# A convolution on pair features: TensorE's first pass as a loop over eight tiles, with the sums taken out every four tiles

### What is the reference?

```python
PARTITIONS = _partitions()          # the 15 set partitions of (i0, i1, o0, o1)

def _conv_ref(X, weights, bias):    # one basis einsum per partition, over N = 2048
    Y = None
    for i, blocks in enumerate(PARTITIONS):
        Yi = _basis_apply(X, weights[i], blocks, eye_n, ones_n)
        Y = Yi if Y is None else Y + Yi
    return Y + jnp.sum(bias)

def _gn(v, G=8, eps=1e-5):
    B_, C_, H_, W_ = v.shape
    g = v.reshape(B_, G, C_ // G, H_, W_)
    m = jnp.mean(g, axis=(2, 3, 4), keepdims=True)
    s = jnp.var(g, axis=(2, 3, 4), keepdims=True)
    return ((g - m) / jnp.sqrt(s + eps)).reshape(v.shape)

x = x + _conv_ref(_gn(x), L0_conv_weights, L0_conv_bias)
x = x + _conv_ref(_gn(x), L1_conv_weights, L1_conv_bias)
x = x + _conv_ref(_gn(x), L2_conv_weights, L2_conv_bias)
x = x + _conv_ref(_gn(x), L3_conv_weights, L3_conv_bias)
```

### What does the change do?

- The order of the tiles pairs a column block with its complement, so that any four tiles in succession (a quad) come from at most two row ranges.
- Two mark columns of each chunk replace the one column of ones: of the marks, the one that belongs to the tile's row range within its quad holds ones. A tile grows from 16 x 129 to 16 x 132 words in each partition. The elements of the two chunks of a group of four rows now alternate in a tile, so that TensorE reads them with a stride of two.
- There are eight slots instead of four. The buffers of the strips shrink from 17 to 13 strips ahead of the slots, and the slots hold eight strips instead of four in the second pass.
- PSUM gathers a quad instead of a row range, so that ScalarE copies it out 68 times instead of 32 times, marks included, and GpSimd adds the products and, in one or two further additions, the row sums.
- TensorE's instructions for the tiles from the ninth on are one loop whose body is eight tiles.
- The loads of the weights come before the first tile, and the 13 small loads of the matrices move from the tile queue to ScalarE's queue, one for each quad from the sixth on.

```diff
@@ -16,13 +16,14 @@
 CHUNKS = RANGE // WROWS
 REGIONS = CHUNKS // COLS
 BANK_REGIONS = 4
-SUMS = 20
-TWO = 2 * WIDE + 1
-VW = CHUNKS // 2 * TWO
+MARKS = 2
+FOUR = PAIR * SUB + MARKS * COLS
+VW = RANGE // SUB * FOUR
+QUAD = 4
+V_SLOTS = 2 * QUAD
 ROWS = 6 * CH
 FEATS = 5 * CH
 EPS = 1e-5
-V_SLOTS = 4
 U_, V_, E_, B_, P_, Q_ = (slice(CH * k, CH * k + CH) for k in range(6))
 
 
@@ -32,7 +33,20 @@
 
 def pair_tiles(n):
 
-    return [(r, J) for r in range(n // RANGE) for J in range(r * RANGE // BLK, n // BLK)]
+
+    nb = n // BLK
+    out = []
+    for J in range(nb // 2 + 1):
+        for e in range(2):
+            for first in (J, nb - J) if 0 < J < nb // 2 else (J,):
+                out += [(2 * first + e, k) for k in range(first, nb)]
+    return out
+
+
+def quads(n):
+
+    tiles = pair_tiles(n)
+    return [list(dict.fromkeys(r for r, _ in tiles[t:t + QUAD])) for t in range(0, len(tiles), QUAD)]
 
 
 def strips(n):
@@ -51,20 +65,19 @@
     x = x[0]
     xt = np.ascontiguousarray(x.transpose(0, 2, 1))
     tiles = pair_tiles(n)
-    v = np.zeros((len(tiles), BLK, CHUNKS // 2, TWO), np.float32)
-    v[:, :, :, WIDE] = 1.0
+    v = np.zeros((len(tiles), BLK, RANGE // SUB, FOUR), np.float32)
     row, col = np.arange(RANGE)[:, None], np.arange(BLK)[None]
     for t, (r, J) in enumerate(tiles):
+        at = PAIR * SUB + COLS * quads(n)[t // QUAD].index(r)
+        v[t, :, :, at:at + COLS] = 1.0
         rows, cols = slice(r * RANGE, (r + 1) * RANGE), slice(J * BLK, (J + 1) * BLK)
         for h, a in enumerate((x, xt)):
             blk = a[:, rows, cols]
             if r * RANGE // BLK == J:
                 i, j = row + r * RANGE, col + J * BLK
                 blk = np.where((i <= j if h == 0 else i < j)[None], blk, np.float32(0))
-            blk = blk.reshape(CH, CHUNKS // 2, 2, WROWS, BLK).transpose(4, 1, 2, 0, 3)
-            for k in range(2):
-                at = k * (WIDE + 1) + h * CH * WROWS
-                v[t, :, :, at:at + CH * WROWS] = blk[:, :, k].reshape(BLK, CHUNKS // 2, CH * WROWS)
+            blk = blk.reshape(CH, RANGE // SUB, SUB, BLK).transpose(3, 1, 0, 2)
+            v[t, :, :, h * CH * SUB:(h + 1) * CH * SUB] = blk.reshape(BLK, RANGE // SUB, CH * SUB)
     z = np.zeros((len(strips(n)), 2, CH, SUB, n), np.float32)
     for q, strip in enumerate(strips(n)):
         for at, g, j, width in strip:
...
@@ -184,7 +197,7 @@
         def sem(name):
             return ctx.enter_context(nc.semaphore(name))
 
-        Z_OWN = 17
+        Z_OWN = 13
         early = sb("early", [BLK, V_SLOTS * VW])
         ring_own = sb("ring_own", [BLK, Z_OWN, n])
         vbuf = early[:, :].rearrange("p (s w) -> p s w", s=V_SLOTS)
...
@@ -264,8 +277,8 @@
         wtmp = place_buf[:, 2 * wsize:place_size].rearrange("p (k l o) -> p k l o", k=4, l=LAYERS)
         ps = ctx.enter_context(nc.psum_tensor("ps", [BLK, 8, 512], F32))
 
-        def regions(r):
-            half = ps[:, r % 2 * 4:r % 2 * 4 + 4, 0:BANK_REGIONS * (WIDE + 2)]
+        def regions(q):
+            half = ps[:, q % 2 * 4:q % 2 * 4 + 4, 0:BANK_REGIONS * (WIDE + MARKS)]
             return half.rearrange("p b (m w) -> p b m w", m=BANK_REGIONS)
 
         dia_acc = ps[0:FEATS, 0, 512 - FEATS:512]
@@ -276,10 +289,9 @@
 
         ident, sub = c("ident"), c("sub")
 
-        def by_channel(s):
-            slot = vbuf[:, s]
-            return bass.AP(slot.tensor, slot.offset, [list(slot.ap[0]), [WROWS, PAIR], [TWO, CHUNKS // 2],
-                                                      [WIDE + 1, 2], [1, WROWS]])
+        def chunk(s, k, width):
+            rows = vbuf[:, s].rearrange("p (q e b) -> p q e b", q=RANGE // SUB, b=COLS)
+            return rows[:, k // COLS, 0:width, k % COLS]
 
         v_in = [sem(f"v_in{s}") for s in range(V_SLOTS)]
         z_in = [sem(f"z_in{s}") for s in range(TWOS + 1)]
...
@@ -304,26 +316,18 @@
                 buf, s, _ = home(u)
                 sp.dma_start(buf, half if s == TWOS else twos[units[u][0] // 2]).then_inc(z_in[s], 16)
 
+            for layer in range(LAYERS):
+                sp.dma_start(wt[:, layer], weights[layer].rearrange("k c o -> c k o")).then_inc(weights_in, 16)
+                sp.dma_start(bias_sb[:, layer], biases[layer].rearrange("(z k) -> z k", z=1)).then_inc(weights_in, 16)
             for t in range(len(tiles)):
                 if t >= V_SLOTS:
                     sp.wait_ge(gram_done, t - V_SLOTS + 1)
                     sp.wait_ge(summed, t - V_SLOTS + 1)
                 sp.dma_start(vbuf[:, t % V_SLOTS], v[t]).then_inc(v_in[t % V_SLOTS], 16)
                 if t == V_SLOTS - 1:
-                    for layer in range(LAYERS):
-                        sp.dma_start(wt[:, layer], weights[layer].rearrange("k c o -> c k o")).then_inc(weights_in, 16)
-                        sp.dma_start(bias_sb[:, layer],
-                                     biases[layer].rearrange("(z k) -> z k", z=1)).then_inc(weights_in, 16)
                     sp.dma_start(const[:, :], const_f32).then_inc(const_in, 16)
                     sp.dma_start(dia2[:, :, :], dia_pair).then_inc(dia_loaded, 16)
                     sp.dma_start(dia_in[:, :, :], dia).then_inc(dia_loaded, 16)
-                if t == len(tiles) // 2:
-                    sp.wait_ge(place_done, 1)
-                    for m, dst in enumerate((step_m, step_mean)):
-                        for rb in range(6):
-                            sp.dma_start(dst[rb * CH:(rb + 1) * CH], place[m][:, :, rb, :]).then_inc(matrices_in, 16)
-                    sp.wait_ge(beta_done, 1)
-                    sp.dma_start(step_mean[96:97], brow[:, :, :]).then_inc(matrices_in, 16)
             sp.wait_ge(matrices_in, 16 * 13)
             sp.wait_ge(dia_cov_done, 1)
             for u in range(own_twos + 1):
@@ -353,15 +357,20 @@
                 ins.then_inc(pool_own, 1)
                 pool.wait_ge(pool_own, own[0])
 
-            def add_gram(r):
-                pool.wait_ge(gram_staged, r + 1)
-                if r:
-                    pool.wait_ge(gram_added, r)
-                nc.gpsimd.tensor_tensor(gram_all[:, :, 0:WIDE], gram_all[:, :, 0:WIDE], stage[:, r % 2],
-                                        ALU.add).then_inc(gram_added, 1)
+            def add_quad(q):
+                got = stage[:, q % 2]
+                pool.wait_ge(gram_staged, q + 1)
+                if q:
+                    pool.wait_ge(gram_added, q)
+                nc.gpsimd.tensor_tensor(gram_all[:, :, 0:WIDE], gram_all[:, :, 0:WIDE], got[:, :, 0:WIDE], ALU.add)
+                for k, r in enumerate(spans[q]):
+                    rows = row_sum[:, r * REGIONS:(r + 1) * REGIONS]
+                    last = nc.gpsimd.tensor_tensor(rows, rows, got[:, :, WIDE + k], ALU.add)
+                last.then_inc(gram_added, 1)
 
             link(nc.gpsimd.memset(gram_all[:, :, :], 0.0))
             link(nc.gpsimd.memset(col_sum[:, :, :], 0.0))
+            link(nc.gpsimd.memset(row_sum[:, :], 0.0))
             pool.wait_ge(weights_in, 16 * 2 * LAYERS)
             coefs, mean_coefs = place
 
@@ -437,29 +446,31 @@
                 pool.wait_ge(summed, t + 1)
                 if t:
                     pool.wait_ge(sum_added, t)
-                nc.gpsimd.tensor_tensor(col_sum[:, J], col_sum[:, J], part_sum[:, t % SUMS], ALU.add).then_inc(sum_added, 1)
-                if last_of_range[r] == t and r:
-                    add_gram(r - 1)
-            add_gram(nr - 1)
+                nc.gpsimd.tensor_tensor(col_sum[:, J], col_sum[:, J], part_sum[:, t % sums], ALU.add).then_inc(sum_added, 1)
+                if t % QUAD == QUAD - 1 and t > QUAD:
+                    add_quad(t // QUAD - 1)
+            add_quad(len(spans) - 1)
 
         @block.scalar
         def _(act):
-            for r in range(nr):
-                act.wait_ge(gram_done, last_of_range[r] + 1)
-                if r >= 2:
-                    act.wait_ge(gram_added, r - 1)
-                nc.scalar.activation(stage[:, r % 2].rearrange("p (b m) w -> p b m w", m=BANK_REGIONS),
-                                     regions(r)[:, :, :, 1:1 + WIDE], ACT.Copy).then_inc(gram_staged, 1)
-                for k in range(COLS):
-                    lanes = slice(k * WIDE, (k + 1) * WIDE)
-                    at = 0 if k % 2 else WIDE + 1
-                    last = nc.scalar.activation(
-                        row_sum[lanes, r * REGIONS:(r + 1) * REGIONS].rearrange("p (b m) -> p b m", m=BANK_REGIONS),
-                        regions(r)[lanes, :, :, at], ACT.Copy)
-                last.then_inc(sums_taken, 1)
-                if r == 1:
+            for q in range(len(spans)):
+                act.wait_ge(gram_done, QUAD * (q + 1))
+                if q >= 2:
+                    act.wait_ge(gram_added, q - 1)
+                nc.scalar.activation(stage[:, q % 2].rearrange("p (b m) w -> p b m w", m=BANK_REGIONS),
+                                     regions(q), ACT.Copy).then_inc(gram_staged, 1)
+                if q == 1:
```

(85 more changed lines are left out.)

### What did one profiled run look like?

The page is one execution under the profiler, slowest core; times in us unless marked ns, Lnnn a source line. Parts: engine busy times, 40 slices in busy tenths (PEclk is TensorE's granted clock), DMA queues, the critical chain, the costliest instruction groups (busy, mean ns, idle before and its releaser), DMA issues.

```text
span 2101.3 us, 42968 instructions
## 1 busy us (share of the span) xinstructions
PE 1631.1 (78%) x19730; PEld 1001.9 (48%) x19730; DVE 1379.6 (66%) x1285; ACT 48.0 (2%) x108; POOL 171.2 (8%) x371
## 2 busy tenths in 40 slices
PE   6777777777777776999977778778778778788773
PEld 6677777776777765334333333333333333333331
DVE  7888998788888984367655554555555555555553
ACT  0000000000000020000000000000000000000000
POOL 5111111111122240000000000000000000000000
PEclk9999999999999995799999999998999999999997
DMA  9999999999999996299999999999999999999998
GB/s 377 367 372 379 397 389 380 351 372 384 372 372 368 391 390 262 85 382 432 429 430 432 430 432 429 432 430 431 432 429 432 430 431 431 430 432 430 431 431 367
DMA packets 79083, 830.21 MB, mean 395 GB/s; under 512 B 10616, under 2 KB 10744, under 8 KB 11320
## 3 DMA queue, kind: packets, MB, share of 16 engines
q1 hardware_dynamic: 60200, 558.37, 65.7%
q10 hardware_dynamic: 18704, 269.10, 30.0%
HBM read 558.05 MB, written 269.09 MB: 394 GB/s over the span
## 4 chain that ended last, share of the span: by engine, by line
another core or an unknown queue 45%; PE 24%; DMA 19%; issue 6%; DVE 3%; SPq 2%; ACT 0%; DVEq 0%
DMA early<-pairs 15%; PE ps L666 14%; PE ps L746 6%; DMA out<-ring_own 2%; DVE part_sum L504 2%; SPq L305 2%; DMA ring_own<-strip_in 1%; SPq L324 0%; PE ps L725 0%; PE ps L727 0%; PE ps L721 0%; PE ps L681 0%; PE ps L675 0%; PE ps L753 0%
## 5 line engine op out<-in xcount | busy, mean ns | idle before, releaser
L746 PE MATMUL ps<-ring_own,mixer 128*128 128x512 f32 x1668 | 793.9, 634 | 178.4 <-DMA ring_own<-strip_in 148.7
L504 DVE TENSOR_REDUCE part_sum<-early 128x32 f32<-128x2048 f32 x272 | 663.7, 2444 | 113.0 <-DMA early<-pairs 106.2
L666 PE MATMUL ps<-early 128*64 128x65 f32 x17408 | 583.9, 227 | 194.8 <-issue 140.9
L626 DVE SCALAR_TENSOR_TENSOR ring_own<-ps,row_sum,stage 128x1536 f32<-128x1536 f32 (+3 forms) x313 | 402.1, 1285 | 434.4 <-PE ps L746 434.4
L666 PEld LDWEIGHTS ps<-early 128*64 128x64 f32 x17408 | 553.5, 142 | 225.1 <-issue 161.2
L746 PEld LDWEIGHTS ps<-ring_own,mixer 128*128 128x128 f32 x1668 | 330.9, 203 | 642.6 <-issue 594.8
L746 PE MATMUL ps<-early,mixer 128*128 128x512 f32 x384 | 181.1, 628 | 43.9 <-DMA early<-strip_in 35.8
L634 DVE SCALAR_TENSOR_TENSOR ring_own<-ps,row_sum,stage 128x456 f32<-128x456 f32 (+54 forms) x412 | 178.6, 475 | 0.0
L626 DVE SCALAR_TENSOR_TENSOR early<-ps,row_sum,stage 128x1024 f32<-128x1024 f32 (+1 forms) x72 | 92.3, 1282 | 96.8 <-PE ps L746 96.8
L746 PEld LDWEIGHTS ps<-early,mixer 128*128 128x128 f32 x384 | 75.5, 201 | 149.2 <-issue 136.8
L440 POOL TENSOR_TENSOR col_sum<-col_sum,part_sum 128x32 f32<-128x32 f32 x272 | 68.3, 251 | 597.0 <-DVE part_sum L504 594.7
(11 more groups left out here) (136 smaller groups left out, 131.8 us busy)
## 6 DMA issues: line engine op xcount, KB each, us to landing
early<-pairs SPq DMA_DIRECT2D x272, 1032.0 KB, 7.8
ring_own<-strip_in SPq DMA_DIRECT2D x104, 2048.0 KB, 23.3
out<-ring_own ACTq DMA_DIRECT2D x104, 2048.0 KB, 63.4
early<-strip_in SPq DMA_DIRECT2D x24, 2048.0 KB, 23.3
out<-early ACTq DMA_DIRECT2D x24, 2048.0 KB, 64.3
const<-const_f SPq DMA_DIRECT2D x1, 781.0 KB, 7.3
ring_own<-dia_pair SPq DMA_DIRECT2D x1, 640.0 KB, 7.5
ring_own<-half_in SPq DMA_DIRECT2D x1, 512.0 KB, 26.3
```

The source lines that it names most:

```text
L504: nc.vector.tensor_reduce(part_sum[:, t % SUMS], by_channel(s), AX.XYZ, ALU.add).then_inc(summed, 1)
L626: ins = nc.vector.scalar_tensor_tensor(buf[:, at + done:at + done + wide * BANK].rearrange("p (b w) -> p b w", b=wide), acc[:, b:b + wide] ...
L666: last = mm(regions(r)[lane:lane + WIDE, m // BANK_REGIONS, m % BANK_REGIONS, 1 - odd:WIDE + 2 - odd], vbuf[:, s, at:at + WIDE], vbuf[:, s ...
L746: last = mm(ps[:, first + at // BANK, 0:piece], mixer[:, :, :].rearrange("p c a -> p (c a)"), buf[:, at:at + piece], start=True, stop=True)
```

### How fast was the old version?

| | us |
|---|---|
| median of 3 runs | 2105.99 (2101.71 to 2107.85) |
| the profiled execution's own time | 2103.07 |
| its span | 2101.3 |
| VectorE, reductions of the first pass (L504) | 663.7 busy, 272 times 2444 ns |
| TensorE, matmuls of the first pass (L666) | 583.9 busy, 194.8 idle before them, of it 140.9 "issue" |
| TensorE, matmuls of the second pass (L746, strips of the larger ring) | 793.9 busy |

### What happened to the run time?

Change in run time: -2.6%.

The changed kernel took 2043.08 us (2041.28 to 2045.34), the one before 2103.85 us beside it: a ratio of 0.9737, 95% interval 0.9715 to 0.9759, so 61 us less. The range of 2074 to 2128 us lay too high.

A forecast was written before the change was run, and what follows sets the result against it. The prediction took the DMA engines as the first pass's limit, or within a few per cent of it. Its terms, 15 + 2 - 4 = 13 us less, gave a forecast of 2093 us, range 2074 to 2128 us.

The forecast's parts named there:

- what the stops are: TensorE, first pass: stops of 1.3 to 1.8 us after each 128 matmuls, read as fetching the next 256 instructions.
- the price of 2.76 us a tile: First pass, tile loads: about 392 GB/s once nothing is late, 751 instead of 766 us over 272 tiles, 15 us less.
- the end of the pass: End of first pass: GpSimd adds the last two groups, 2.4 us each, before VectorE may begin, 4 us more.
- the small loads: First pass, tile queue: twelve small matrix loads no longer hold it up, an estimated 2 us less.
- The way to slower: TensorE's loop: each jump back fetches five pages anew, some 130 us more, 2235 us; chance of slower 0.31.
- the slots share the credit with the loop: First pass: four slots let instruction fetches delay buffer return; doubled slots and the loop together give DMA without gaps.

### Why was the prediction right on the cause and wrong on the size?

**The cause of the 61 us is that TensorE no longer fetches instructions in the first pass.** Before, it fetched a page of 256 instructions (16 KB) for every two tiles and stood still for it; inside the loop it fetched none. With the loop written out and all else of the change kept, the kernel took 2130.65 us; with the loop, 2043.08 us. The loop is worth 88 us there, and 74 us with four tiles in flight (2124.52 against 2050.28 us). The doubled slots are worth some 7 us (2050.28 against 2043.08 us; the first pass ends 6.9 us earlier in the traces), and the rest of the change, with its larger tiles and later additions, costs 27 us. In sum 27 - 74 - 7 = -54 us against the 2097.47 us that the kernel before took beside these runs; in the comparison that gave 61 us it took 2103.85 us, 6 us more.

**Right: what the stops are.** The prediction read the stops after every 128 matmuls as the fetch of the next 256 instructions, and expected a loop held near the engine to end them. 106 pages of 16 KB in 600 us of the first pass became none, and the "issue" in front of the matmuls went from 110.2 us to none. What it expected of them was smaller: that with four slots they delay the return of buffers. In the trace before, the loads waited for TensorE 150 times between 100 and 700 us, 158.5 us in all, and for VectorE 198 times, 350.9 us.

**Wrong: what a tile costs once nothing stops.** The failed step is the price of 2.76 us a tile. The prediction took the DMA share of 0.99 to 1.00 at 377 to 389 GB/s for the limit of tile traffic, allowed only about 392 GB/s, and got 15 us over 272 tiles. Measured were 422 GB/s and 2.56 us a tile, and the pass ended 65 us earlier. So 389 GB/s was not the limit of the traffic, and the fetches, which the prediction held for a small matter beside that limit, were what kept it there. The share is the time that packets take, and packets were longer on average where TensorE fetched. Over 600 us of each trace (durations of the tile packets in the trace):

```
kernel                  tile packets  median ns  mean ns  over 500 ns  pages fetched by TensorE
before                  27002         312        342      1157         106
changed, written out    26684         319        350      1179         104
changed                 29808         324        325      14           0
```

About eleven packets for each page took over 500 ns, some of them 2 us, so that the share stayed full while less moved. That writing out the loop brings them back is shown; that each fetch lengthens the packets beside it is shown in part. In the kernel before, 6% of the tile packets that started between 0.5 us ahead of a page and 1 us behind it were that long, and 2% of those that started one to three us ahead of it, but many others stood away from any page. A stretch of 15 us in the trace before had reached 411 GB/s; that peak was the sign that a full share did not mean a full rate.

**How a fetch costs time: one way shown, another in part.** The one is the stop: with the loop written out and eight slots, every load waited for TensorE, which paced the pass at 2.88 us a tile. Halving the bytes of each tile cut the stop from 1.46 to 0.38 us a page, and in the same trace the last three stops were 1.8 to 3.1 us, once the traffic was back at 413 GB/s.

The other is the time of the DMA engines. When ScalarE, GpSimd and SyncE were given more instructions and TensorE kept its loop, a tile took 2.64 instead of 2.58 us with as many tiles in flight, and the kernel 2066.05 us, 23 us more. That fetches did this is argued: the queues show half of the pages that were meant, and the traffic was that of the changed kernel for the first 300 of the 600 us (418 against 419 GB/s) and lower behind them (411 against 422 GB/s), with the pages spread evenly.

An estimate, made after the runs from the sizes and counts in the traces, fits both. It supposes two things that the traces, which don't name the engine of a packet, don't show: that each of the 16 engines moves a sixteenth of a tile (66 KB, or 64.5 KB before), and that the pages all go through one of them, so that a tile lands only when that one is done. At 422 GB/s a tile takes 2.56 us (2.50 us before), and that engine has 12% more to move where TensorE fetches 8 KB a tile, 3.7% more with the added waits (70 pages of 8 KB for 227 tiles) and 0.7% more in the changed kernel (13 such pages for 233 tiles). That makes 2.81 us for the kernel before, 2.87 us with the loop written out, 2.66 us with the added waits and 2.58 us for the changed kernel; measured were 2.82, 2.88, 2.64 and 2.58 us. It would also explain why the slots hardly matter, and why the traffic fell late: the other engines would move on until the slots are used up. The trace with the added waits shows something of this kind. A tile's landing is told by sixteen increments of its semaphore. From the first to the last of them it took 5.4 us in the median of the tiles that landed between 100 and 200 us, 8.7 us in the next 100 us, 12.2 us at 300 to 400 us and 13.1 to 13.2 us after 400 us, where the changed kernel had 2.1 us at 100 to 200 us and 4.7 us at 600 to 700 us. After 400 us thirteen increments came within 1.5 us and the last three 5.3, 6.9 and 13.2 us after the first (medians), so more than one part of a tile lagged, and not one as supposed. How the 65 us divide between the stops and the DMA engines stays open.

**Right: the end of the pass. Too small: the small loads.** 4 us more were forecast because GpSimd adds two groups before VectorE may begin; the wait of TensorE there grew by 3.9 us, and what lies behind the pass by 2.7 us. The second pass, with the same bytes, shows no other change. For the small matrix loads that left the tile queue 2 us were counted; in the trace before, the slice of 15 us that holds them moved 259 GB/s where its neighbours moved 367 to 391, which is some 5 us of tile traffic.

**The way to slower did not come.** It had each jump back fetch five pages anew, some 130 us in all (its own figures, 27 instead of 22.5 us for each of 33 turns, make 149 us). TensorE fetched no page inside the loop.

**Little: the slots.** The prediction let the slots share the credit with the loop. With the loop kept, four tiles in flight already had 421 GB/s; with the loop written out, eight gave nothing (2130.65 us, against 2124.52 us with four).

### What carries over to other kernels?

Where an engine's timeline shows stops with the releaser "issue" at equal distances of 256 instructions while DMA is dense, try a static loop, and order the work so that its body is the same each turn. A body of 1,024 matrix instructions ran without a fetch here; a longer one was not tried. This loop bore 2.3% more bytes and twice the evacuations and still won, 2043.08 against 2103.85 us. A DMA share near 1 was no ceiling on the rate (0.99 to 1.00 at 377 to 389 GB/s before, 1.00 to 1.01 at 419 to 422 GB/s after): compare the mean duration of the packets with their median, and the mean rate with the best stretch of the same traffic. Look at the pace of the tiles beside the rate: with instructions added to the other engines it fell by 3% in 300 us in which the traffic stayed. Eight slots instead of four were worth some 7 us with the loop, and nothing against a stop that recurs and makes its engine slower than the transfers (2130.65 against 2124.52 us).

### What did the runs show of the hardware that was not expected?

- 106 pages of 16 KB in 600 us, 1.1% of the DMA engines' time by their own packets, went with 1157 tile packets of over 0.5 us, where the median is 0.31 us; with the loop there were 14.
- With the loop written out, a fetch stops TensorE for 1.46 us on average at 371 to 393 GB/s of traffic and for 0.38 us at 247 GB/s.
- A loop of 1,024 matrix instructions on TensorE ran its turns without a fetch, from 60.1 us to the end of the pass at 716.3 us; what shows of the jump back is up to 0.6 us in front of a weight load, once in a turn.
- Instructions added to other engines slow the tiles too, 2.64 instead of 2.58 us each, with 0.46 MB more of visible fetches in 600 us.
- Matmuls whose weights and moving data are read with a stride of two fp32 words cost hardly more: 4.15 us for 128 with 66 columns (with the loop written out, median of 58 stretches without a gap), against 4.12 us for 128 with 65 columns side by side (46 stretches before).
- VectorE's reduction of 2048 elements a partition went from 2446 to 2286 ns with the new layout of the tile, in which four words of a channel lie together instead of two, and the sum runs over two dimensions instead of three; neither was varied by itself.
